# Epsilon sums to GpSimd, weighing to ScalarE, another order round the second highway layer and on the DMA queues

## The chip, the cores and the metric

The kernel runs on one core of a Trainium2 chip. The metric is the device time of one execution in microseconds (us). Five engines work side by side, each in the order of its own instruction stream: TensorE (PE, with its weight loads PEld), VectorE (DVE), ScalarE (ACT), GpSimd (POOL) and SyncE (SP), which here only issues transfers. They meet at semaphores alone.

## The reference

A small tower of two blocks on 64 images with 36 positions each, width 128, all in float32:

```
x  = patches @ w.T + b                        # 2304 tokens, 768 -> 128
x  = x + LN(x)-fed relative-position attention (8 heads, 64 tokens per sequence), then x + LN(x)
# second block, attention part (no maximum over scores but softmax):
for i in range(2):                            # two highway layers
    t = relu(x @ tW[i] + tb[i]);  c = sigmoid(x @ cW[i] + cb[i])
    x = t * c + x * (1 - c)
A   = relu(x @ a1 + (x @ a2).T + (x * a3) @ x.T + ab)
att = softmax(A) @ x
y   = gates of [x0, att], added to the stream
# then LN, 8-head attention within an image, LN, a router over 8 experts, expert FFN (gelu), residual
```

Each layer norm needs (x - mean) * (variance + 1e-5) ** -0.5.

## The kernel before, in words

The program has three blocks with a barrier between them. `block0` (L210) embeds 18 tiles of 128 tokens and does the first attention. `block1` (L664) does the second block's attentions on 22 groups of 108 tokens (3 images). `block2` (L1193) routes, sorts the tokens by expert with indirect transfers and runs the experts; the change does not touch it.

In `block0` and `block1` each engine runs a software pipeline. `pipeline` (L93) gets a list of (stage, lag) written out by hand; in step k the engine does, in the order of the list, each stage for the tile or group k - lag. The first and last steps are unrolled, the middle (L306 and L731) is a loop of two steps per turn. So the order of the list is the order of the engine's queue, and an instruction that waits holds up everything behind it. Most buffers are pairs, chosen by the parity of the tile; `reused` waits until the tile two back has been read. `done` waits for a producer. PSUM banks are shared by several users in a fixed turn (`USERS`, L308 and L733), and `last_read` (L113) waits for the turn before.

Block 0. ScalarE issues the loads of patches (L463). PE embeds (L374), VectorE adds the bias, makes mean and variance with BN_STATS and BN_AGGR (L581, L583) and adds epsilon (L586), GpSimd raises to the power -0.5 (`root`, L533), VectorE normalises (L591). PE turns and projects, ScalarE copies. The relative shift of the position scores goes through DRAM: ScalarE copies bd out of PSUM (L473), SP writes it to DRAM (L344), waits until it has landed (L345), and reads it back shifted (L351); VectorE then adds it to the scores (L634) and takes maxima (L640). After softmax and output projection comes the second norm (L650 to L657, `root2` L538) and h2, which SP stores (L357). SP's list is `shift_back` with lag 3, then `store` with lag 6. GpSimd's `keys` (L541) spreads k into kb; in its call for tile 2 it first issues the one load of all of block 1's weights w1 (L545), two loads of masks and one of zero rows.

Block 1, for one group: first moments (L1099), x0 = normed tokens (L1062), turned by PE and copied to x0T. `highway` on PE (L841, L842) makes two products in one bank; `highway` on ScalarE (L976, L978) makes relu and gate (a tanh) of it; `differ` on GpSimd (L808) makes mix = relu - x; `blend` (L1076) and `highway` (L1085) on VectorE make x1T, and with layer two x2T. VectorE's `weigh` (L1092) makes aT = x2T * a3 + a2. `gram` on PE (L908 to L916) sums three products in a bank: masks, x2T with a1, and aT with x2T. Then `gate_scores` (gm, L1143), `gate_maxima` (gneg), ScalarE's `gate_exp` (ge), VectorE's sums and gp (L1154 to L1164), PE's turning of gp, `gather` (L851), `gates` (L867, L868), y, and `third_residual` (L1135). The moments of the fourth layer give x4 (L1168), x4T, and q, k, v. `copy(kS, ...)` on ScalarE and `keys` on GpSimd (kb, L818, 128x432) feed the scores (L927); VectorE takes maxima (L1180), ScalarE eight exponentials (L967), PE turns them and multiplies by v (L903), VectorE divides, PE projects out, `fourth_residual` makes y5 and its moments, `norm5` nb, which PE turns (`turn("n", ...)`) for the router's logits.

The three `moments` calls of a step (L1045 to L1056) end with the addition of epsilon on VectorE (L1054), and three `root` stages on GpSimd (L796 to L802) make rstd0, rstd4 and rstd5.

Of the kernel before, what the change touches and what calls it, by code (L numbers as in the profile page):

```python
# [24 lines left out]
ALU = mybir.AluOpType  # L25
# [17 lines left out]
SLOTS = SLOT_TILES * P  # L43

# [165 lines left out]
def block0(nc, ctx, sem, banks, bank01, W, col, row, w, w1, cols, bias_rows, patches, weights, weights1,  # L210
           columns, rows, weights_in, weights1_in, stored, bd_dram, hs_dram, zeros, pads_zero, image_masks):
    def sb(name, shape, dt=F32):
        return ctx.enter_context(nc.sbuf_tensor(name, shape, dt))
# [42 lines left out]
    half_pow = sb("half_pow", [P, 1])  # L256

# [75 lines left out]
    def _(sp):  # L333
# [26 lines left out]
        pipeline(sp, [(shift_back, 3), (store, 6)], TILES, *LOOP)  # L360
# [200 lines left out]
    def _(dve):  # L561
# [13 lines left out]
        def embedded(t):  # L575
# [71 lines left out]
        def first_residual(t):  # L647
# [16 lines left out]
def block1(nc, ctx, sem, banks, V, col, row, Wident, w_head_mask, sent, h_all, xb_all, n_all, lg_all, hs_dram, stored,  # L664
# [17 lines left out]
    pow_col = sb("pow_col", [P, 1])  # L682
    half_bias = sb("half_bias", [P, 4])
# [105 lines left out]
    def _(pool):  # L789
        nc.gpsimd.memset(half_col[:, :], 0.5).then_inc(s["consts"], 1)  # L790
        nc.gpsimd.memset(pow_col[:, :], -0.5).then_inc(s["consts"], 1)
        nc.gpsimd.memset(v17[0][:, :, :], 1.0).then_inc(s["consts"], 1)
        nc.gpsimd.memset(v17[1][:, :, :], 1.0).then_inc(s["consts"], 1)
        pool.wait_ge(s["consts"], 4)
# [26 lines left out]
        def add_bo(t):  # L821
# [5 lines left out]
            (differ(2, relu2, x1T, mix2, "x2_done"), 3), (keys, 5), (root(5, ve5, rstd5, "nb_done"), 8),  # L827
            (root(4, ve4, rstd4, "x4_done"), 4), (differ(1, relu1, x0T, mix1, "x1_done"), 2), (add_bo, 5),
            (root(0, ve0, rstd0, "x0_done"), 0)],
            GROUPS, *LOOP)  # L830
    @block.tensor
    def _(pe):
        pe.wait_ge(weights1_in, 48)
        pe.wait_ge(s["consts"], 6)
# [73 lines left out]
        def gram(t):  # L908
            done(pe, "aT_done", t)
# [4 lines left out]
            nc.tensor.matmul(out, x2T[t.par][:, :], col("a1").broadcast_to([P, G]), start=False, stop=False)  # L914
            nc.tensor.matmul(out, aT[t.par][:, :], x2T[t.par][:, :], start=False, stop=True)\
# [24 lines left out]
        def project_turned(user, weights, now):  # L940
# [11 lines left out]
            (turn("x4", x4, "x4_done", "x4T_done"), 3), (gather, 2), (highway(1, x1T, "x1_done"), 1),  # L952
            (project_turned("k", "Wk", "k_done"), 3), (turn("n", nb, "nb_done", "nT_done"), 7), (gates, 2),
# [5 lines left out]
    def _(act):  # L959
        act.wait_ge(s["halves"], 6)  # L960
        act.wait_ge(s["consts"], 6)
# [44 lines left out]

        def gate_exp(t):
# [5 lines left out]
        def values(t):  # L1013
# [6 lines left out]
            (copy(kS, AT["k"][:, 0:G], "k_done", "kb_done", "k_copied", bias=col("bk1")), 3), (gates, 2),  # L1020
            (exponentials, 4), (copy(x0T, AT["x0"][:, 0:G], "x0T_done", "yT_done", "x0T_copied"), 0), (gate_exp, 1),
# [522 lines left out]
```

## Time and profile before

| | |
|---|---|
| median of 3 runs | 517.02 us (515.9 to 517.76) |
| the profiled execution: its own time, its span | 516.81 us, 514.7 us |
| busy in the span: PE, DVE, ACT, POOL | 394.4 us, 312.8 us, 299.7 us, 172.1 us |
| block 0, about | 0 to 158 us |
| block 1, about | 160 to 408 us |
| block 2, about | 410 us to the end |

The span is that of the instructions on the chip; some 2 us of the execution lie round it. The page also shows the granted clock of PE in 40 slices, tenths of full speed: it falls to 5 where a block fills or empties. Times in a row of the order of time are from the start of the span.

### The profile page before, as it was taken

To read this page: it belongs to the slowest core of one execution; us is meant where nothing else is said; L and a number is where in the kernel's file an instruction comes from. 1 tells how busy PE (TensorE), PEld (TensorE's weight loads), DVE (VectorE), ACT (ScalarE), POOL (GpSimd) and SP (SyncE) were. 2 spreads that over 40 slices of the span, in tenths; PEclk is the share of its full clock that TensorE was granted. 3 is DMA by queue.
4 is the path that set the end of the run, shared out by engine and by line. 5 is a ranking of instruction groups with operands and counts; after the bars stand their busy time and mean duration, and the time that the engine had idled before them with its cause. 6 is when DMAs were issued, how large, how long until landed. Compare 5 with 4: busy or idle time off the path is not lost. (4 is left out here: it accounts for less than half of the span.)

```text
span 514.7 us, 12165 instructions
## 1 busy us (share of the span) xinstructions
PE 394.4 (77%) x2998; PEld 314.3 (61%) x2999; DVE 312.8 (61%) x1132; ACT 299.7 (58%) x994; POOL 172.1 (33%) x270
## 2 busy tenths in 40 slices
PE   4795999999761588999889889889998410099991
PEld 4564767666441466777677677677776310099991
DVE  2344676676663466798888888888875350035551
ACT  1463767777640245788777778778787200067770
POOL 1241323323211122343343343434332037524452
PEclk9977999999955556899999999999999655589996
DMA  5564665655412970000000000000000002223330
GB/s 175 194 219 118 189 189 178 185 173 153 135 35 63 371 297 7 4 15 11 15 15 9 9 17 9 9 17 9 9 18 20 13 29 89 77 69 94 101 88 26
DMA packets 45520, 44.44 MB, mean 86 GB/s; under 512 B 22840, under 2 KB 39052, under 8 KB 45040
## 3 DMA queue, kind: packets, MB, share of 16 engines
q1 hardware_dynamic: 40448, 31.33, 20.3%
q10 hardware_dynamic: 2592, 7.08, 4.3%
q0 software_dynamic: 2448, 5.65, 3.4%
q8 instruction: 14, 0.23, 0.2%
q14 instruction: 18, 0.15, 0.1%
HBM read 27.05 MB, written 17.90 MB: 87 GB/s over the span
## 5 line engine op out<-in xcount | busy, mean ns | idle before, releaser
L800 POOL TENSOR_TENSOR rstd<-ve,pow_col 108x1 f32<-108x1 f32 x66 | 37.0, 561 | 120.6 <-DVE ve L1054 120.6
L480 ACT ACTIVATE ex<-s,less 128x64 f32<-128x64 f32 x144 | 36.3, 336 | 17.8 <-DVE less L640 16.6
L967 ACT ACTIVATE ex<-bank,less 108x108 f32<-108x108 f32 x176 | 44.4, 361 | 0.4 <-DVE less L1180 0.4
L374 PE MATMUL bank<-w,patch 128*128 128x128 f32 x216 | 31.9, 303 | 11.2 <-DMA patch<-patches 5.6
L976 ACT ACTIVATE relu<-bank,cols 128x108 f32<-128x108 f32 x44 | 15.4, 350 | 40.8 <-PE bank L842 40.8
L903 PE MATMUL bank<-v,pT 108*108 108x68 f32 x352 | 36.4, 257 | 0.7 <-ACT pT L992 0.7
L1275 POOL DMA_INDIRECT out<-res,to x25 | 24.0, 959 | 38.3 <-DVE res L1452 36.1
L1363 ACT ACTIVATE hT<-bank,first_w 128x128 f32<-128x128 f32 x100 | 28.5, 368 | 13.9 <-PE bank L1324 13.9
L903 PEld LDWEIGHTS bank<-v,pT 108*108 108x108 f32 x352 | 35.3, 176 | 0.9 <-ACT pT L992 0.9
L374 PEld LDWEIGHTS bank<-w,patch 128*128 128x128 f32 x216 | 28.6, 212 | 11.7 <-issue 5.9
L634 DVE TENSOR_TENSOR s<-bank,bs 128x512 f32<-128x512 f32 x18 | 12.5, 692 | 36.1 <-DMA bs<-bd_dram 36.0
L1317 PE MATMUL bank<-w,nt 128*128 128x128 f32 x25 | 7.5, 301 | 34.9 <-DMA nt<-sorted_dram 34.9
L1356 ACT ACTIVATE t2T<-bank,cols 128x128 f32<-128x128 f32 x25 | 11.6, 465 | 37.7 <-PE bank L1317 37.5
L1436 DVE COPY first_w<-W_sb 128x516 f32 x25 | 10.8, 430 | 35.9 <-ACT hT L1363 33.6
L538 POOL TENSOR_TENSOR rstd<-ve,half_pow 128x1 f32<-128x1 f32 x18 | 9.9, 548 | 67.0 <-DVE ve L657 67.0
L1324 PE MATMUL bank<-t2T,first_w 128*128 128x128 f32 x200 | 29.1, 292 | 0.1
L1268 POOL DMA_INDIRECT sorted_dram<-sent,slot x22 | 21.6, 980 | 19.3 <-issue 19.3
L1339 PE MATMUL bank<-W_sb,hT 128*128 x200 | 27.4, 280 | 0.4 <-ACT hT L1363 0.4
L1324 PEld LDWEIGHTS bank<-t2T,first_w 128*128 128x128 f32 x200 | 25.9, 202 | 2.0 <-issue 0.8
L533 POOL TENSOR_TENSOR rstd<-ve,half_pow 128x1 f32<-128x1 f32 x18 | 9.9, 551 | 49.0 <-DVE ve L586 49.0
L1317 PEld LDWEIGHTS bank<-w,nt 128*128 128x128 f32 x25 | 3.7, 149 | 35.3 <-issue 34.9
L1339 PEld LDWEIGHTS bank<-W_sb,hT 128*128 128x128 f32 x200 | 24.3, 192 | 0.8 <-issue 0.6
(202 smaller groups left out, 1200.2 us busy)
## 6 DMA issues: line engine op xcount, KB each, us to landing
bd_dram<-bd SPq DMA_DIRECT2D x18, 508.0 KB, 2.8
patch<-patches ACTq DMA_DIRECT2D x18, 384.0 KB, 3.2
bs<-bd_dram SPq DMA_DIRECT2D x36, 128.0 KB, 3.1
sorted_dram<-empty SPq DMA_DIRECT2D x1, 3225.0 KB, 15.3
W_sb<-W SPq DMA_DIRECT2D x1, 2064.0 KB, 18.4
W_sb<-W SPq DMA_DIRECT2D x1, 2048.0 KB, 22.1
rest<-sorted_dram SPq DMA_DIRECT2D x25, 65.0 KB, 1.8
nt<-sorted_dram SPq DMA_DIRECT2D x25, 64.0 KB
```

What stands on the lines that cost most here:

```text
L374: mm = nc.tensor.matmul(AT["embed"][:, 0:P], patch[t.par][:, c * P:(c + 1) * P], W("tok", c * P, (c + 1) * P), start=(c == 0), stop=(c == ...
L480: e = nc.scalar.activation(ex[t.par][:, h * IMAGES:(h + 1) * IMAGES], s1[t.par][:, h, :], ACT.Exp, bias=less[t.par][:, h:h + 1])
L634: nc.vector.tensor_tensor(s1[t.par][:, :, :].rearrange("p (b h) j -> p b (h j)", b=2), AC[:, :, 0:HALF * IMAGES], bs[t.par][:, :].rearrang ...
L800: nc.gpsimd.tensor_tensor(rstd[t.par][:, :], ve[t.par][:, :], pow_col[0:G, :], ALU.pow)\
L903: mm = nc.tensor.matmul(T[0:G, b, at:at + FOUR], pT[t.par][:, h, :], v17[t.par][:, b * HALF:(b + 1) * HALF, :].rearrange("p h d -> p (h d) ...
L967: e = nc.scalar.activation(ex[t.par][:, h, :], S[0:G, h // HALF, (h % HALF) * G:(h % HALF + 1) * G], ACT.Exp, bias=less[t.par][:, h:h + 1])
L976: nc.scalar.activation(relu[t.par][:, :], at[:, 0:G], ACT.Relu, bias=col(f"tb{k}"))
L1268: pool.indirect_dma_start(out=sorted_dram, out_offset=bass.IndirectOffsetOnAxis(ap=slot[0:rows, g:g + 1], axis=0), in_=sent[0:rows, g, :], ...
L1275: pool.indirect_dma_start(out=out, out_offset=bass.IndirectOffsetOnAxis(ap=to[t.par][:, 0:1], axis=0), in_=res[t.par][:, :], in_offset=Non ...
L1324: mm = nc.tensor.matmul(HT[t.par][:, c * P:(c + 1) * P], first_w[t.par][:, c * P:(c + 1) * P], tT[t.par][:, :], start=True, stop=True)
L1339: mm = nc.tensor.matmul(YB[t.par][:, 0:P], hT[t.par][:, c * P:(c + 1) * P], W2_sb[:, bass.ds(e * FF + c * P, P)], start=(c == 0), stop=(c ...
L1363: g = nc.scalar.activation(hT[t.par][:, c * P:(c + 1) * P], HT[t.par][:, c * P:(c + 1) * P], ACT.Gelu_apprx_tanh, bias=first_w[t.par][:, F ...
```

## The change

- Block 0 and block 1: VectorE no longer adds epsilon. GpSimd does it, in a `tensor_tensor` with a column of 1e-5, just ahead of the power, and waits for the aggregate instead of ve.
- Block 0: w1 is loaded in five parts of columns, one in each of the calls of `keys` for tiles 0 to 4; the masks and the zero rows follow in the call for tile 5 (it was all in the call for tile 2). SP's list is `store` with lag 7, then `shift_back` with lag 3.
- Block 1: `weigh` moves from VectorE to ScalarE, between its gates and the exponentials. `gram` waits for x2T first and for aT only ahead of its third product.
- Block 1, orders: on GpSimd `keys` stands ahead of the second `differ`, and `root(0)` follows it (it was the last of a step; its lag goes from 0 to 1, which is the same turn one place later). On PE the projection k and the turning of nb stand ahead of the second highway layer. On ScalarE the copy of kS stands ahead of the second highway layer (it was the first of the next step). On VectorE blend and highway of layer two stand ahead of the scale of x0.

```diff
-        pipeline(sp, [(shift_back, 3), (store, 6)], TILES, *LOOP)
+        pipeline(sp, [(store, 7), (shift_back, 3)], TILES, *LOOP)
...
         def root(t):
+            pool.wait_ge(mv_done, t.n + 1)
+            after(pool, xn_done, t.n - 1)
+            nc.gpsimd.tensor_tensor(ve[t.par][:, :], mv[t.par][:, 1:2], eps[:, :], ALU.add).then_inc(ve_done, 1)
             pool.wait_ge(ve_done, t.n + 1)
-            after(pool, xn_done, t.n - 1)
             nc.gpsimd.tensor_tensor(rstd[t.par][:, :], ve[t.par][:, :], half_pow[:, :], ALU.pow).then_inc(rstd_done, 1)
...
         def keys(t):
 
-            if isinstance(t.n, int) and t.n == 2:
-
-                pool.dma_start(w1[:, :], weights1).then_inc(weights1_in, 16)
+            if isinstance(t.n, int) and t.n < W1_PARTS:
+
+                part = slice(t.n * WIDTH_W1 // W1_PARTS, (t.n + 1) * WIDTH_W1 // W1_PARTS)
+                pool.dma_start(w1[:, part], weights1[:, part]).then_inc(weights1_in, 16)
+            if isinstance(t.n, int) and t.n == W1_PARTS:
                 at = AT_W1["member"][0]
                 for b in range(2):
...
-            dve.wait_ge(mv_done, t.n + 1)
-            after(dve, rstd_done, t.n - 1)
-            nc.vector.tensor_scalar(ve[t.par][:, :], mv[t.par][:, 1:2], EPS, None, ALU.add).then_inc(ve_done, 1)
...
-        def root(k, ve, rstd, used):
+        def root(k, mv, ve, rstd, used):
             def stage(t):
+                done(pool, f"mv{k}_done", t)
+                reused(pool, used, t)
+                nc.gpsimd.tensor_tensor(ve[t.par][:, :], mv[t.par][:, 1:2], eps[0:G, :], ALU.add)\
+                  .then_inc(s[f"ve{k}_done"], 1)
                 done(pool, f"ve{k}_done", t)
-                reused(pool, used, t)
                 nc.gpsimd.tensor_tensor(rstd[t.par][:, :], ve[t.par][:, :], pow_col[0:G, :], ALU.pow)\
...
         pipeline(pool, [
-            (differ(2, relu2, x1T, mix2, "x2_done"), 3), (keys, 5), (root(5, ve5, rstd5, "nb_done"), 8),
-            (root(4, ve4, rstd4, "x4_done"), 4), (differ(1, relu1, x0T, mix1, "x1_done"), 2), (add_bo, 5),
-            (root(0, ve0, rstd0, "x0_done"), 0)],
+            (keys, 5), (differ(2, relu2, x1T, mix2, "x2_done"), 3), (root(0, mv0, ve0, rstd0, "x0_done"), 1),
+            (root(5, mv5, ve5, rstd5, "nb_done"), 8), (root(4, mv4, ve4, rstd4, "x4_done"), 4),
+            (differ(1, relu1, x0T, mix1, "x1_done"), 2), (add_bo, 5)],
...
         def gram(t):
-            done(pe, "aT_done", t)
+            done(pe, "x2_done", t)
             bank_read(pe, "gram", t)
...
             nc.tensor.matmul(out, x2T[t.par][:, :], col("a1").broadcast_to([P, G]), start=False, stop=False)
+            done(pe, "aT_done", t)
             nc.tensor.matmul(out, aT[t.par][:, :], x2T[t.par][:, :], start=False, stop=True)\
...
-            (turn("x4", x4, "x4_done", "x4T_done"), 3), (gather, 2), (highway(1, x1T, "x1_done"), 1),
-            (project_turned("k", "Wk", "k_done"), 3), (turn("n", nb, "nb_done", "nT_done"), 7), (gates, 2),
+            (turn("x4", x4, "x4_done", "x4T_done"), 3), (gather, 2), (project_turned("k", "Wk", "k_done"), 3),
+            (turn("n", nb, "nb_done", "nT_done"), 7), (highway(1, x1T, "x1_done"), 1), (gates, 2),
...
+        def weigh(t):
+            done(act, "x2_done", t)
+            reused(act, "gram_done", t)
+            nc.scalar.activation(aT[t.par][:, :], x2T[t.par][:, :], ACT.Identity, scale=col("a3"), bias=col("a2"))\
+              .then_inc(s["aT_done"], 1)
...
         pipeline(act, [
-            (copy(kS, AT["k"][:, 0:G], "k_done", "kb_done", "k_copied", bias=col("bk1")), 3), (gates, 2),
-            (exponentials, 4), (copy(x0T, AT["x0"][:, 0:G], "x0T_done", "yT_done", "x0T_copied"), 0), (gate_exp, 1),
+            (gates, 2), (weigh, 1), (exponentials, 4), (copy(x0T, AT["x0"][:, 0:G], "x0T_done", "yT_done", "x0T_copied"), 0), (gate_exp, 1),
...
+            (copy(kS, AT["k"][:, 0:G], "k_done", "kb_done", "k_copied", bias=col("bk1")), 2),
             (highway(1, relu2, gate2, "x2_done"), 0),
...
-            (maxima, 5), (scale(x0, lambda t: h_all[:, t.n, :], 0, mv0, rstd0, "x0T_done", "x0_done"), 0),
-            (blend(2, mix2, gate2, mixb2), 2), (highway(2, x1T, mixb2, x2T, "gram_done", "x2t_done"), 2), (weigh, 2),
+            (maxima, 5), (blend(2, mix2, gate2, mixb2), 2),
+            (highway(2, x1T, mixb2, x2T, "gram_done", "x2t_done", "aT_done"), 2),
+            (scale(x0, lambda t: h_all[:, t.n, :], 0, mv0, rstd0, "x0T_done", "x0_done"), 0),
```

`W1_PARTS` is 5. `root2` and `moments` change as `root` and the first norm do; a memset and the counts that others wait for follow.

## Rows read from the trace of the kernel before

**Rows 1.** Busy time by stretch: length, PE, PEld, DVE, ACT, POOL, clock, DMA share, GB/s
```profile
163.60:212.90 49.30, 36.58 (x168) 28.27 (x168) 28.66 (x101) 20.96 (x75) 13.04 (x25) 0.58 0.51 188
212.90:376.50 163.60, 149.66 (x1184) 121.86 (x1185) 140.30 (x516) 127.32 (x458) 64.76 (x117) 1.00 0.04 12
```

**Rows 2.** Order of time, VectorE, weighing of group 4 and of group 21
```profile
212.48 0.34 DVE L1092 TENSOR_SCALAR aT<-x2T,cols 128x108 f32<-128x108 f32 x1
...
376.49 0.33 DVE L1092 TENSOR_SCALAR aT<-x2T,cols 128x108 f32<-128x108 f32 x1
```

**Rows 3.** Waits of PE, 212.9 to 376.5 us: total us, times, longest
```profile
PE bank L841 <- DVE x1T L1085: 8.4, 14, 0.9
PE bank L913 <- DVE aT L1092: 3.5, 15, 0.4
PE bank L883 <- DVE gp L1164: 1.3, 5, 0.3
```

**Rows 4.** Order of time, VectorE, in a steady step
```profile
294.62 0.18 DVE L1051 BATCH_NORM_AGGREGATE mv<-stats 108x2 f32<-108x6 f32 x1
294.84 0.15 DVE L1054 TENSOR_SCALAR ve<-mv 108x1 f32<-108x1 f32 x1
294.95 0.27 DVE L1076 SCALAR_TENSOR_TENSOR mixb<-gate,mix 128x108 f32<-128x108 f32 x1
295.25 0.27 DVE L1085 SCALAR_TENSOR_TENSOR x1T<-mixb,x0T 128x108 f32<-128x108 f32 x1
...
297.91 0.86 DVE L1085 SCALAR_TENSOR_TENSOR x2T<-mixb,x1T 128x108 f32<-128x108 f32 x1
298.80 0.34 DVE L1092 TENSOR_SCALAR aT<-x2T,cols 128x108 f32<-128x108 f32 x1
299.05 0.26 DVE L1104 SCALAR_TENSOR_TENSOR rx<-tr,x0T 128x108 f32<-128x108 f32 x1
```

**Rows 5.** Order of time, VectorE, four of the 18 additions of shifted scores
```profile
24.98 0.69 DVE L634 TENSOR_TENSOR s<-bank,bs 128x512 f32<-128x512 f32 x1 [5.87 <-DMA bs<-bd_dram]
...
43.20 0.69 DVE L634 TENSOR_TENSOR s<-bank,bs 128x512 f32<-128x512 f32 x1 [7.77 <-DMA bs<-bd_dram]
...
57.39 0.69 DVE L634 TENSOR_TENSOR s<-bank,bs 128x512 f32<-128x512 f32 x1 [1.26 <-DMA bs<-bd_dram]
...
119.59 0.69 DVE L634 TENSOR_TENSOR s<-bank,bs 128x512 f32<-128x512 f32 x1 [0.99 <-DMA bs<-bd_dram]
```

**Rows 6.** DMA issues: count, KB each, median us to landing
```profile
w<-weights POOLq DMA_DIRECT2D x1, 1283.5 KB, 7.0
```

**Rows 7.** Order of time, GpSimd: w1's issue; mix2, kb and a root in a steady step
```profile
28.46 0.78 POOL L545 DMA_DIRECT2D w<-weights  x1
...
297.06 0.41 POOL L808 TENSOR_TENSOR mix<-relu,x1T 128x108 f32<-128x108 f32 x1
297.63 1.01 POOL L818 TENSOR_TENSOR kb<-kS,in_half 128x432 f32<-128x432 f32 x1 [0.16 <-ACT kS L986]
298.60 0.57 POOL L800 TENSOR_TENSOR rstd<-ve,pow_col 108x1 f32<-108x1 f32 x1
```

**Rows 8.** Order of time, ScalarE: a bd copy of block 0, the steady step
```profile
130.73 1.00 ACT L473 ACTIVATE bd<-bank 128x1016 f32<-128x1016 f32 x1
...
295.03 0.26 ACT L986 ACTIVATE x4T<-bank 128x108 f32<-128x108 f32 x1
...
296.56 0.34 ACT L978 ACTIVATE gate<-bank,half_bias 128x108 f32<-128x108 f32 x1
297.12 0.36 ACT L986 ACTIVATE kS<-bank,cols 128x108 f32<-128x108 f32 x1
```

**Rows 9.** Order of time, PE, second highway layer in a steady step
```profile
286.19 0.47 PE L841 MATMUL bank<-x1T,w 128*128 128x108 f32 x2 [0.92 <-DVE x1T L1085]
```

**Rows 10.** Order of time, SP, block 0: a store and the transfer behind it
```profile
131.88 1.16 SPq L357 DMA_DIRECT2D hs_dram<-h  x2
133.08 1.29 SPq L344 DMA_DIRECT2D bd_dram<-bd  x1
```

More of the change, by code:

```diff
@@ L43 @@
 SLOTS = SLOT_TILES * P
+W1_PARTS = 5
 AT_H, AT_WEIGHT, AT_TOKEN = P, 2 * P, 2 * P + 1
@@ L256, in block0 @@
     half_pow = sb("half_pow", [P, 1])
+    eps = sb("eps", [P, 1])
     patch_in = [sem("patch_in_even"), sem("patch_in_odd")]
@@ L525, in _ @@
         nc.gpsimd.memset(half_pow[:, :], -0.5).then_inc(half_pow_set, 1)
+        nc.gpsimd.memset(eps[:, :], EPS).then_inc(half_pow_set, 1)
         for p in range(2):
             nc.gpsimd.memset(vv[p][:, :, :, :], 0.0).then_inc(ones_set, 1)
-        pool.wait_ge(half_pow_set, 1)
+        pool.wait_ge(half_pow_set, 2)
         def root(t):
+            pool.wait_ge(mv_done, t.n + 1)
+            after(pool, xn_done, t.n - 1)
+            nc.gpsimd.tensor_tensor(ve[t.par][:, :], mv[t.par][:, 1:2], eps[:, :], ALU.add).then_inc(ve_done, 1)
             pool.wait_ge(ve_done, t.n + 1)
-            after(pool, xn_done, t.n - 1)
             nc.gpsimd.tensor_tensor(rstd[t.par][:, :], ve[t.par][:, :], half_pow[:, :], ALU.pow).then_inc(rstd_done, 1)
         def root2(t):
+            pool.wait_ge(mv2_done, t.n + 1)
+            after(pool, nrm_done, t.n - 1)
+            nc.gpsimd.tensor_tensor(ve2[t.par][:, :], mv2[t.par][:, 1:2], eps[:, :], ALU.add).then_inc(ve2_done, 1)
             pool.wait_ge(ve2_done, t.n + 1)
-            after(pool, nrm_done, t.n - 1)
             nc.gpsimd.tensor_tensor(rstd2[t.par][:, :], ve2[t.par][:, :], half_pow[:, :], ALU.pow)\
@@ L682, in block1 @@
     pow_col = sb("pow_col", [P, 1])
+    eps = sb("eps_", [P, 1])
     half_bias = sb("half_bias", [P, 4])
@@ L832, in _ @@
     def _(pe):
-        pe.wait_ge(weights1_in, 48)
-        pe.wait_ge(s["consts"], 6)
+        pe.wait_ge(weights1_in, 16 * (W1_PARTS + 2))
+        pe.wait_ge(s["consts"], 7)
         def highway(k, xin, x_name):
@@ L960, in _ @@
         act.wait_ge(s["halves"], 6)
-        act.wait_ge(s["consts"], 6)
+        act.wait_ge(s["consts"], 7)
         def exponentials(t):
@@ L1033, in _ @@
     def _(dve):
-        dve.wait_ge(weights1_in, 48)
+        dve.wait_ge(weights1_in, 16 * (W1_PARTS + 2))
         for i, name in enumerate(("cb0", "cb1", "frb", "ffb")):
@@ L1042, in _, with moments @@
         nc.vector.tensor_scalar(bq_scaled[:, :], col("bq1"), SCALE, None, ALU.mult).then_inc(s["halves"], 1)
-        dve.wait_ge(s["consts"], 6)
-        def moments(k, src, stats, mv, ve):
+        dve.wait_ge(s["consts"], 7)
+        def moments(k, src, stats, mv):
             def run(t):
@@ L1051, in run @@
                 nc.vector.bn_aggr(mv[t.par][:, :], stats[t.par][:, :]).then_inc(s[f"mv{k}_done"], 1)
-                done(dve, f"mv{k}_done", t)
-                reused(dve, f"rstd{k}_done", t)
-                nc.vector.tensor_scalar(ve[t.par][:, :], mv[t.par][:, 1:2], EPS, None, ALU.add)\
-                  .then_inc(s[f"ve{k}_done"], 1)
             return run
@@ L1087, in highway @@
             return stage
-        def weigh(t):
-            done(dve, "x2_done", t)
-            reused(dve, "gram_done", t)
-            nc.vector.tensor_scalar(aT[t.par][:, :], x2T[t.par][:, :], col("a3"), col("a2"), ALU.mult, ALU.add)\
-              .then_inc(s["aT_done"], 1)
         def first_moments(t):
@@ L1098, in first_moments @@
                 dve.wait_ge(loaded, 32)
-            moments(0, h_all[:, t.n, :], stats0, mv0, ve0)(t)
+            moments(0, h_all[:, t.n, :], stats0, mv0)(t)
         def first_part(t):
```

10 lines of the change are left out of this document (4 added, 6 removed).

## The prediction

> **What bounds the kernel now.** I read the page first, then busy times by stretch, then the waits and the order of time of each engine in one steady step of the second attention. The page says PE is busy 77% of the span, but an average over three stages decides nothing. The stretches [rows 1] split the second attention in two. From 163.6 to 212.9 us it fills: the granted clock is 0.58 of 2.4 GHz, so mostly the 1.2 GHz level. From 212.9 to 376.5 us it runs steadily at the full level; that stretch lies between the weighings of group 4 and group 21 [rows 2], so it is 17 steps of 163.6 / 17 = 9.62 us.
>
> In this stretch PE waits in only three places: 8.4 us for x1T, 3.5 us for aT, 1.3 us for gp, all for VectorE [rows 3]. That is 13.2 us, 0.78 a step. What is left, (163.6 - 13.2) / 17 = 8.85 us a step, is PE's own work: 149.7 busy over 17 steps is 8.80 [rows 1]. VectorE shows 8.25 busy a step, but its instructions follow each other with nothing but hand-overs of some hundredths between them [rows 4], so its real step is the 9.62. So VectorE sets the pace, PE stands 0.78 behind it, and **PE's 8.85 is the floor**. No relief of VectorE can give more than 13.2 us in the steady stretch.
>
> The first block has another loss. VectorE adds the shifted scores when they are back from DRAM. It does so at 24.98, then 43.20 after 7.77 us of idleness, then 57.39 and 119.59 [rows 5]. The last two are 9 steps apart: 6.91 a step. From 24.98 to 57.39 four steps take 32.4 where 27.6 would do: 4.8 us too much. The third round trip shared the DMA engines with one 1283.5 KB load of w1, 7.0 us to landing [rows 6].
>
> **Part by part.** *Epsilon.* VectorE loses three additions a step. In time order an aggregate starts at 294.62, the addition at 294.84, the next at 294.95 [rows 4]: the pair takes 0.33, and without the addition I take 0.13, so 0.20 each, 0.6 a step. GpSimd gains three additions of one column. No row shows one: nothing below, the one-column root above with 0.57. The line through mix (108 columns, 0.41) and kb (432 columns, 1.01) gives 0.41 - 108 x 0.60/324 = 0.21, and I take 0.2 [rows 7]. GpSimd is busy 64.8 / 17 = 3.8 us a step [rows 1], so 0.6 fits. Latency from aggregate to rstd is 0.05 to 0.1 longer; scale4 and norm5 have most of a step of VectorE work or a few tenths in front, so zero to 0.1 a step.
>
> *Weighing.* aT starts at 298.80 and the next instruction at 299.05: 0.25 leaves VectorE [rows 4]. ScalarE takes some 0.36, as the kS copy of the same shape does [rows 8]; between nothing and twice that it makes no difference, for ScalarE is busy 127.3 / 17 = 7.5 a step [rows 1] and stays below 8.85. What is queued behind weigh there is the row of eight exponentials: they would start 0.36 later, but kS has left the place ahead of them with 0.36 too, so they start when they did. Gram's first two matmuls no longer wait for aT, only the third does.
>
> *Order round the second highway.* PE waits 0.92 for x1T at 286.19 [rows 9], while projection k and the turning of nb stand behind; now they stand in front and fill about 0.3 of it. kS is then copied ahead of relu2 instead of behind the gates, and kb runs up to 1.5 us earlier. So up to 0.59 more leaves VectorE. On GpSimd keys now stands ahead of differ2: gate2 ends at 296.56 + 0.34 = 296.90 [rows 8], kS may be ready at about 296.1 and kb end at 297.1, so mix2 starts at 297.1, as now (297.06). root0 comes behind it with 0.2 + 0.55, and VectorE's scale of x0, now behind x2T, may wait 0.3 for it.
>
> VectorE's step becomes 9.62 - 0.6 - 0.25 - 0.59 + 0.3 = 8.5, below PE's 8.85. **PE becomes the bound.** Not every wait goes, since VectorE is only 0.35 ahead on average and its orders are fixed. I leave 0.2 of wait a step: (0.78 - 0.2) x 17 = 9.9 us gained, between 1.4 (the port rival) and 13.2.
>
> *Filling.* Six groups go through one long chain at the low clock. The first gram gains the two matmuls ahead of aT and the root that stood ahead of mix2 (0.55), the later ones part of their aT waits, at most the 0.5 to 0.9 that aT and two slow matmuls take. I take 0.6 for each of five: 3.0 us, from 1 to 6; more if denser work brings the high clock sooner. Emptying, 376.5 to 410 us: zero, with 0.1 for each of the last roots either way.
>
> *w1 in five parts.* Each is 257 KB, issued before one of the first five keys, and costs GpSimd 0.78 at issue [rows 7] if it costs what the whole does; kb has more than that ahead of content. The bytes are the same, but no round trip meets all of them. Two ends: all of the 4.8 comes back, or each part lengthens its own round trip by a fifth of 7.0, 1.4 us, and nothing comes back, -2.2. I take 1.3 of added waiting on the first trips, on which PE waits anyway: 3.5 us gained. The masks and the zero rows, now at the sixth group, are 0.3 MB and meet one trip of a steady step, with under 1 us.
>
> *Stores first on SP.* h2's store was issued from 131.88 to 133.04, and bd, copied by 131.73 [rows 8], went out at 133.08 [rows 10]. A store of the step before needs no wait, so bd goes out some 1.1 us sooner. In steady steps of block 0 PE is the bound and this buys nothing. In the last two, with no patches left, it does: 1.1 us. h2's buffers get free one step later but are still a step ahead. Memsets and changed counts: zero, beside the barrier.
>
> **Sum**: 9.9 + 3.0 + 3.5 + 1.1 = 17.5 us off the profiled execution's 516.8 gives 499.3. That execution stands 0.2 under the median of the runs, 517.0, so 499.5.
>
> **The port, rule against row.** With kb beside x2T the second operand's instruction took 0.86 instead of 0.27 and with the one-column root at 298.60 beside aT at 298.80 the weighing took its usual 0.34 [rows 4, 7]. So the long GpSimd operation blocks and the one-column one does not, and I charge the added additions nothing on VectorE. The Trainium skill, SBUF — State Buffer, "Who interferes with whom", says a GpSimd instruction that reads SBUF holds the shared pair for its whole length against a VectorE instruction with two SBUF inputs. By that rule each added addition could hold VectorE up for its length, which is the next case; for kb the trace agrees.
>
> **Rivals.** *The port moves the stall.* kb moved into other two-operand instructions (x1T, mixb1) keeps the 0.59, and each new addition stalls VectorE 0.2: VectorE 9.62 - 0.85 + 0.6 + 0.1 = 9.5, the steady gain is 1 to 2 us, the rest 7.6: about 508. For it: kb 0.3 earlier than I place it would meet x1T. Against it: root beside aT. Chance 0.17. *All waits go*: 13.2 steady, filling 6 with an earlier high clock, 4.8 and 1.1: 25 us, 492. Chance 0.15. *Keys ahead of differ2 makes it slower.* mix2 is on the way to x2T and gram, and keys with 1.0 us is now before it. If kS came as late as today (297.12 to 297.48 [rows 8]), mix2 would start at 298.5 instead of 297.06, 1.4 us a step later. In 22 steps that is 31 us, less the 17.5: 530. It decides against the change from where kS is over 0.8 us behind the time I gave it. Against it: x4T is copied at 295.03 [rows 8] and k then follows at once. Chance 0.05. *Nothing moves*: VectorE's relief turns into waits for root0, and the parts cost what the stall did: 515 to 518, chance 0.04.
>
> **Numbers.** My forecast has 0.59. Its own range, from the bounds of its terms, is 493 to 506. 490 to 510 takes in the port and most of the case with all waits gone. About 0.3%, 1.5 us, is what a measurement of this kernel tells from no change. Faster 0.91, same 0.03, slower 0.06.
>
> **What would show it.** Right: steps of 9.0 to 9.1 us between weighings; PE waits under 4 us in 17 steps; x2T at 0.27; kb ending before mix2, and mix2 no later than 0.1 behind gate2's end; VectorE with some idle time before x (root0); additions on GpSimd near 0.2; no score addition idle over 4 us after the first; bd out within 0.1 of its copy in the last steps. Wrong: x2T or mixb still at 0.86 or 0.90, the additions on GpSimd near 0.5, VectorE without idle time, or mix2 behind a late kb.

## The result, and the profile after

| | before | after |
|---|---|---|
| median of the runs, us | 516.72 (515.9 to 517.76, 4 runs) | 502.69 (496.66 to 506.7, 4 runs) |
| ratio, with its 95% interval | | 0.969 [0.960, 0.978] |
| profiled execution / its span, us | 516.8 / 514.7 | 496.66 / 494.9 |
| start to 18th addition of shifted scores | 146.21 | 141.96 |
| from there to x2T of group 0 | 26.71 | 25.83 |
| filling, x2T of group 0 to group 4 | 39.26 | 36.07 |
| steady, x2T of group 4 to group 21 (17 steps) | 163.41 | 153.84 |
| x2T of group 21 to the end | 139.11 | 137.20 |

The changed kernel is faster. The profiled execution was the fastest of its four; a repeat on another chip gave 501.29 against 515.21, and both pairs of medians say 14 us. The ratio leaves out the slow run of 506.7 us (granted clock 0.869), the median doesn't. The five stages are cut at instructions that both kernels have, so the differences add up: 4.25 + 0.88 + 3.19 + 9.57 + 1.91 = 19.8 us of span. Half of it is the steady stage. How much of the rest is the change and how much is this one execution, the experiments tell in part.

Busy time by stretch of the changed kernel, the filling and the steady stage (columns as in [rows 1]):

```profile
158.30:203.90 45.60, 32.95 (x161) 24.68 (x162) 22.66 (x84) 21.34 (x75) 14.44 (x35) 0.67 0.55 204
203.90:357.70 153.80, 149.79 (x1186) 123.17 (x1186) 120.79 (x451) 133.16 (x476) 74.20 (x167) 1.00 0.05 13
```

PE is busy 149.79 us, as in [rows 1], in a stretch 9.8 shorter. VectorE fell from 140.3 to 120.8, ScalarE took 5.8 more and GpSimd 9.4 more. Order of time on VectorE in one steady step:

```profile
291.29 0.18 DVE L1067 BATCH_NORM_AGGREGATE mv<-stats 108x2 f32<-108x6 f32 x1
291.49 0.27 DVE L1088 SCALAR_TENSOR_TENSOR mixb<-gate,mix 128x108 f32<-128x108 f32 x1
291.80 0.27 DVE L1097 SCALAR_TENSOR_TENSOR x1T<-mixb,x0T 128x108 f32<-128x108 f32 x1
...
292.73 1.06 DVE L1186 TENSOR_REDUCE less<-bank 108x8 f32<-108x864 f32 x1
294.03 0.27 DVE L1088 SCALAR_TENSOR_TENSOR mixb<-gate,mix 128x108 f32<-128x108 f32 x1 [0.24 <-POOL mix L817]
294.33 0.27 DVE L1097 SCALAR_TENSOR_TENSOR x2T<-mixb,x1T 128x108 f32<-128x108 f32 x1
294.75 0.35 DVE L1074 TENSOR_SCALAR x<-sent,mv,rstd 108x128 f32 x1
295.01 0.26 DVE L1110 SCALAR_TENSOR_TENSOR rx<-tr,x0T 128x108 f32<-128x108 f32 x1
```

x2T takes 0.27 where it took 0.86 [rows 4]. From the start of an aggregate to that of the next instruction it is 0.14 on average over the stage, where with the addition between them it was 0.34 (43 places in either kernel, those with no wait). Behind x2T stands the scale of x0, with no wait for its root. GpSimd in the same step:

```profile
292.63 0.91 POOL L827 TENSOR_TENSOR kb<-kS,in_half 128x432 f32<-128x432 f32 x1 [1.74 <-ACT kS L996]
293.53 0.41 POOL L817 TENSOR_TENSOR mix<-relu,x1T 128x108 f32<-128x108 f32 x1
293.90 0.19 POOL L806 TENSOR_TENSOR ve<-mv,eps_ 108x1 f32<-108x1 f32 x1
294.17 0.55 POOL L809 TENSOR_TENSOR rstd<-ve,pow_col 108x1 f32<-108x1 f32 x1
294.68 0.19 POOL L806 TENSOR_TENSOR ve<-mv,eps_ 108x1 f32<-108x1 f32 x1
294.95 0.73 POOL L809 TENSOR_TENSOR rstd<-ve,pow_col 108x1 f32<-108x1 f32 x1
```

kb now runs beside the maxima (less), a reduction, and neither is longer for it (less took 1.06 in the kernel before too). ScalarE in the same step:

```profile
291.38 0.26 ACT L996 ACTIVATE x4T<-bank 128x108 f32<-128x108 f32 x1 [0.24 <-PE bank L885]
...
292.20 0.35 ACT L996 ACTIVATE kS<-bank,cols 128x108 f32<-128x108 f32 x1 [0.34 <-PE bank L955]
...
293.11 0.34 ACT L988 ACTIVATE gate<-bank,half_bias 128x108 f32<-128x108 f32 x1
...
294.67 0.46 ACT L1020 ACTIVATE aT<-x2T,cols 128x108 f32<-128x108 f32 x1
```

kS is ready at 292.55, 0.9 ahead of gate2's end at 293.45, so kb is nearly through when mix2 can start (293.53, 0.08 behind gate2). Waits in the steady stage of the changed kernel (total us, times, longest):

```profile
DVE mixb L1088 <- POOL mix L817: 7.4, 15, 0.8
DVE mixb L1088 <- ACT gate L988: 2.9, 2, 1.4
DVE stats L1065 <- issue: 2.8, 13, 0.4
...
DVE x L1074 <- POOL rstd L809: 0.3, 1, 0.3
...
PEld bank L885 <- DVE x L1074: 3.9, 6, 0.6
```

VectorE now waits, and for mix2, not for a root. In the first attention, additions of shifted scores of the changed kernel, the first, second and fifth:

```profile
26.26 0.69 DVE L641 TENSOR_TENSOR s<-bank,bs 128x512 f32<-128x512 f32 x1 [6.87 <-DMA bs<-bd_dram]
31.11 0.69 DVE L641 TENSOR_TENSOR s<-bank,bs 128x512 f32<-128x512 f32 x1 [2.14 <-DMA bs<-bd_dram]
...
53.04 0.69 DVE L641 TENSOR_TENSOR s<-bank,bs 128x512 f32<-128x512 f32 x1 [2.21 <-DMA bs<-bd_dram]
```

The wait of 7.77 us in [rows 5] is gone; none after the first is over 2.5 up to here. But SyncE's queue near the end of the block, in the changed kernel, still shows this:

```profile
131.47 1.30 SPq L354 DMA_DIRECT2D bs<-bd_dram  x2
134.25 1.15 SPq L360 DMA_DIRECT2D hs_dram<-h  x2
135.44 0.58 SPq L347 DMA_DIRECT2D bd_dram<-bd  x1
```

bd was copied by 133.83 and went out at 135.44, 1.6 us later, behind a store that itself waited for h2. That is [rows 10] again.

### The profile page after: what moved, and what is told of

It reads as the page before. It is cut to its first block and busy times, and to the rows that moved or that the text cites. A ratio compares the mean times of both kernels' runs of the same rounds, so it can differ in the third digit from the quotient of the medians.

```text
span 494.9 us, 12093 instructions
## 1 busy us (share of the span) xinstructions
PE 387.4 (78%) x2998; PEld 310.1 (63%) x2999; DVE 280.7 (57%) x1008; ACT 306.9 (62%) x1016; POOL 193.7 (39%) x378
## 3 DMA queue, kind: packets, MB, share of 16 engines
q1 hardware_dynamic: 40448, 31.33, 21.6%
## 5 line engine op out<-in xcount | busy, mean ns | idle before, releaser
L809 POOL TENSOR_TENSOR rstd<-ve,pow_col 108x1 f32<-108x1 f32 x66 | 39.0, 591 | 5.2
L806 POOL TENSOR_TENSOR ve<-mv,eps_ 108x1 f32<-108x1 f32 x66 | 13.0, 197 | 65.0 <-DVE mv L1067 65.0
L912 PE MATMUL bank<-v,pT 108*108 108x68 f32 x352 | 37.4, 259 | 0.7 <-ACT pT L1002 0.7
L377 PE MATMUL bank<-w,patch 128*128 128x128 f32 x216 | 30.5, 294 | 8.6 <-DMA patch<-patches 6.8
L1363 ACT ACTIVATE t2T<-bank,cols 128x128 f32<-128x128 f32 x25 | 11.6, 465 | 37.9 <-PE bank L1324 37.8
L827 POOL TENSOR_TENSOR kb<-kS,in_half 128x432 f32<-128x432 f32 x22 | 19.9, 906 | 36.8 <-ACT kS L996 36.8
L377 PEld LDWEIGHTS bank<-w,patch 128*128 128x128 f32 x216 | 27.3, 203 | 9.4 <-DMA w<-weights 5.4
L641 DVE TENSOR_TENSOR s<-bank,bs 128x512 f32<-128x512 f32 x18 | 12.5, 692 | 36.1 <-DMA bs<-bd_dram 36.1
L1275 POOL DMA_INDIRECT sorted_dram<-sent,slot x22 | 21.6, 980 | 19.6 <-issue 19.6
L1088 DVE SCALAR_TENSOR_TENSOR mixb<-gate,mix 128x108 f32<-128x108 f32 x44 | 13.0, 296 | 22.7 <-POOL mix L817 16.2
```

What stands on the lines that cost most here:

```text
L377: mm = nc.tensor.matmul(AT["embed"][:, 0:P], patch[t.par][:, c * P:(c + 1) * P], W("tok", c * P, (c + 1) * P), start=(c == 0), stop=(c == ...
L827: nc.gpsimd.tensor_tensor(kb[t.par][:, :, :], over(kS[t.par][:, :], 1, HALF, [P, HALF, G]), over(in_half1[:, :], 2, G, [P, HALF, G]), ALU. ...
L912: mm = nc.tensor.matmul(T[0:G, b, at:at + FOUR], pT[t.par][:, h, :], v17[t.par][:, b * HALF:(b + 1) * HALF, :].rearrange("p h d -> p (h d) ...
L1275: pool.indirect_dma_start(out=sorted_dram, out_offset=bass.IndirectOffsetOnAxis(ap=slot[0:rows, g:g + 1], axis=0), in_=sent[0:rows, g, :], ...
```

## Experiments

Every kernel's trace is cut in the same way. "First" is from the first to the fifth addition of shifted scores, "then" from the fifth to the eighteenth, "filling" and "steady" as in the table above. The text of a stage is often the same in two kernels, and that gives its spread.

| kernel | first | then | filling | steady | time, us (ratio to before, 95%) |
|---|---|---|---|---|---|
| before | 32.41 | 88.82 | 39.26 | 163.41 | 516.72 |
| changed | 26.78 | 88.92 | 36.07 | 153.84 | 502.69 (0.969 [0.960, 0.978]) |
| a0 changed again | 27.49 | 88.86 | 36.76 | 153.83 | 501.29 (0.974 [0.972, 0.976]) |
| a1 w1's parts only | 27.98 | 92.03 | 36.61 | 163.29 | 513.90 (0.996 [0.993, 0.999]) |
| a2 w1 in one load | 32.75 | 88.93 | 37.23 | 153.82 | 504.13 (0.979 [0.976, 0.983]) |
| a3 old orders | 26.97 | 90.68 | 37.16 | 158.51 | 507.93 (0.989 [0.985, 0.993]) |
| b1 orders only | 31.75 | 88.56 | 38.33 | 159.45 | one run: 509.57 |
| b4 keys behind mix2 | 27.14 | 89.71 | 38.78 | 172.14 | one run: 519.99 |
| b5 epsilon on VectorE | 27.28 | 90.17 | 37.16 | 155.86 | one run: 503.40 |
| b6 weighing on VectorE | 29.11 | 90.64 | 34.51 | 155.96 | one run: 502.43 |
| c1 store at lag 8 | 26.96 | 87.37 | 37.15 | 153.83 | 499.05 (0.968 [0.962, 0.973]) |
| d1 loop written out | 28.27 | 88.23 | 38.63 | 151.17 | 499.84 (0.968 [0.965, 0.972]) |
| e1 old GpSimd order | 27.95 | 90.54 | 39.96 | 162.64 | one run: 514.29 |
| f1 c1 and d1 | 26.83 | 86.91 | 36.08 | 151.29 | 495.30 (0.959 [0.956, 0.961]) |

Where a kernel leaves the second attention alone, its steady stage repeats to 0.1 us (163.41 and 163.29; 153.84, 153.83, 153.82 and 153.83). So one run is enough for that column. The first attention and the filling don't repeat so well: the same text gave 88.2 to 90.7 in "then" (eight kernels) and 36.1 to 38.6 in filling (six).

**a0, the changed kernel again.** No edit.

> The changed kernel once more, to have its spread: its four runs so far go from 496.7 to 506.7 us, where the kernel before stays within 0.4%. Theory 1 (the parts of w1): if the spread comes from how transfers meet in block 0, the time of the last addition of shifted scores (141.96 in the trace so far) moves by several us between traces, and the steady step stays 9.05. Theory 2 (the clock while block 1 fills): the last addition stays within 1 us, and the way from it to the fifth x2T (61.9 us so far) moves. Median 500 to 504 by both.

501.29 us (500.6 to 502.06), and a steady stage of 153.83 against 153.84. The 496.66 of the first profile is not the kernel's usual time; the ratio is 0.974. The two profiles are 3.9 us of span apart, and no one stage has it: 1.9 lie ahead of the 18th addition (141.96 and 143.82), 0.7 in the filling, 1.4 behind the steady stage.

**a1, the parts alone, and a2, all but the parts.** a1 is the kernel before with the load of w1 cut in five:

```
-            if isinstance(t.n, int) and t.n == 2:
-                pool.dma_start(w1[:, :], weights1)...
+            if isinstance(t.n, int) and t.n < W1_PARTS:
+                part = slice(t.n * WIDTH_W1 // W1_PARTS, (t.n + 1) * WIDTH_W1 // W1_PARTS)
+                pool.dma_start(w1[:, part], weights1[:, part])...
```

> Kernel before, with w1 in five parts and nothing else. My theory: this alone is the 4.2 us by which the last addition of shifted scores came earlier, and the first addition comes 1.3 later: 512 to 513.5 us, ratio 0.992. Rival (the store order on SP gave part of it): 514 to 515. Rival (the spread of the changed kernel is in the parts): its runs differ by over 1%.

> Changed kernel, with w1 in one load before the third key as in the kernel before. My theory: block 0 loses the 4.2 us again, all else stays: 4 to 5 us over the changed kernel of the same call, one idle time near 8 us before an addition of shifted scores. Rival (spread from the parts): its runs agree within 0.4%.

The parts are worth 504.13 - 501.29 = 2.8 us in the changed kernel. In the one before they are worth 1.3 us by the medians and 0.4% (2 us) by the ratio, with an interval from 0.5 to 3.5 us. The theories had 4.2 and 4 to 5. The table says in part why it isn't more. "First" falls from 32.3 (before, b1, a2) to 27.5 (mean of the eleven with parts): 4.8 us, all of the loss named in the prediction. The first addition itself comes later, at 25.3 in those three and 26.8 in those eleven: 1.45 lost. And "then" rises from 88.8 to 90.0 (mean of the nine with parts and without the later store of c1): 1.2 lost, of which a1 with its 92.03 makes up a good part; without it the mean is 89.7, and the eight lie 2.5 apart. 4.8 - 1.45 - 1.2 = 2.1.

These are means, and the single pairs don't agree. In a1's profile the 18th addition comes at 146.50, no earlier than in the kernel before and b1 (146.21 and 145.29). In a2 it comes at 147.68, and at 144.1 on average in the eight that differ from it in block 0 by the parts alone. a2 is also 1.5 to 2.4 later than the kernel before and b1, though it has the epsilon additions of the first attention on GpSimd, so nothing shows a gain from moving those. Where the spread of the changed kernel comes from stays open: a1's ten runs lie 1.1% apart, as its rival has it, but a0's five, with the parts too, lie within 0.3%, and a2's four, without them, 0.7% apart.

a1 shows a second thing. Its second attention is the one before, instruction for instruction, yet its filling is 2.65 shorter. Busy time by stretch, x2T of group 3 to x2T of group 4, in the kernel before and then in a1:

```profile
201.10:212.20 11.10, 10.30 (x62) 8.48 (x62) 7.21 (x24) 7.18 (x27) 3.21 (x6) 0.69 0.03 7
```

```profile
201.00:209.70 8.70, 7.71 (x62) 6.30 (x63) 6.83 (x24) 6.83 (x26) 3.29 (x6) 1.00 0.03 9
```

The same 62 matmuls at a granted clock of 0.69 take 11.1 us, at 1.00 they take 8.7. The clock rose one step earlier. Which step it rises in is not set by the text of this stage alone. So of the 3.2 us that the two profiles show in the filling, up to 2.6 can be that.

**a3, the four orders as before.** The changed kernel with PE's, ScalarE's, VectorE's and GpSimd's lists of the second attention as before; epsilon stays on GpSimd and the weighing on ScalarE. **b1** is the other half: the kernel before with the four new lists alone.

> Changed kernel with the four orders of block 1 as before; epsilon stays on GpSimd and the weighing on ScalarE. My theory (kb beside x2T holds VectorE up): x2T takes 0.86 again, VectorE's step is 9.62 - 0.85 = 8.8 plus its edges, and since its wait chain to aT is 0.6 longer, the steady step is 9.3 to 9.4, 4 to 6 us over the changed kernel. Rival (PE's floor of 8.85 is all that counts, so the relief of 0.85 was enough): x2T 0.86 too, but the step 9.05 to 9.1 and the time within 1 us of the changed kernel but for the filling.

> The kernel before with the other four orders of the second attention alone; epsilon additions and the weighing stay on VectorE, w1 in one load. Read from the steady stage, x2T of group 4 to x2T of group 21 (17 steps: before 163.4, 9.61 a step; changed kernel 153.8, 9.05; changed kernel with the old orders 158.5, 9.32). Theory (VectorE's relief and PE's floor): kb lies beside no two-operand instruction of VectorE, so x2T takes 0.27 and mixb its usual time, which frees 0.6 a step; the epsilon additions still cost VectorE 0.6 and the weighing 0.25, so VectorE needs about 9.6 - 0.6 = 9.0 and sets the pace together with PE: 9.1 to 9.4 a step, 155 to 160 in all, and PE's waits are for x1T or aT. Rival (the terms add up freely): the old orders alone cost 4.7 of the 9.6, so the new orders alone give 163.4 - 4.7 = 158.7. Rival (orders are of use only once VectorE is lighter): 162 to 164.

158.5 and 159.45 are what the first theory of each has. From 163.4 the relief alone (a3) takes 4.9 and the orders alone (b1) 4.0; together 9.6. In b1 x2T takes 0.27 and PE's waits are mostly for x, x1T and gp, so the orders do by themselves what they are there for; the rival that they are of use only behind a lighter VectorE is out, and the sum of the two is near what both give.

**b4, keys put back behind mix2; e1, GpSimd's whole old order.** Both start from the changed kernel.

```
b4: (differ(2, ...), 3), (keys, 5), (root(0, ...), 1), (root(5, ...), 8), ...
e1: (differ(2, ...), 3), (keys, 5), (root(5, ...), 8), ..., (add_bo, 5), (root(0, ...), 0)
```

> The changed kernel with keys put back behind the mix of the second highway on GpSimd; all else stays. Theory: kb runs again right behind mix2, beside x2T or the moments, and holds a two-operand instruction of VectorE for about 0.6 (x2T near 0.86 instead of 0.27); VectorE goes to 8.9 to 9.1 a step, the steady stage to 9.15 to 9.35 a step (155.5 to 159). Rival: what VectorE still waits for in the changed kernel is mix2, which keys in front of it delays (mixb waits for mix 15 times, 7.4 us in all): without keys in front that wait goes and the stage shortens to PE's floor, 8.95 a step (152).

> The changed kernel with GpSimd's order in the second attention alone as before (mix2, keys, the roots 5 and 4, mix1, bo, and root0 last, a step earlier); PE's, ScalarE's and VectorE's orders as changed. With all four orders old the steady stage took 158.5, with keys behind mix2 and root0 still right behind keys 172.1, with the change 153.8. Theory: what costs with keys behind is both kb beside mixb or x2T (0.6 a step) and root0 behind kb (0.4 of wait before x); with root0 last only the first is left: 9.3 to 9.4 a step, 158 to 160. Rival: keys behind mix2 is what costs, wherever root0 stands: 168 to 172.

Both theories were too low, b4's by far: 172.1 where 155.5 to 159 was expected and 162.6 where 158 to 160 was, that is 1.08 and 0.52 a step more than the change. The rivals (152 for b4, 168 to 172 for e1) are refuted with them. Order of time on GpSimd in b4:

```profile
298.03 0.41 POOL L817 TENSOR_TENSOR mix<-relu,x1T 128x108 f32<-128x108 f32 x1 [2.33 <-ACT gate L988]
298.41 0.91 POOL L827 TENSOR_TENSOR kb<-kS,in_half 128x432 f32<-128x432 f32 x1
299.27 0.22 POOL L806 TENSOR_TENSOR ve<-mv,eps_ 108x1 f32<-108x1 f32 x1
299.56 0.59 POOL L809 TENSOR_TENSOR rstd<-ve,pow_col 108x1 f32<-108x1 f32 x1
```

and on VectorE:

```profile
298.54 0.90 DVE L1088 SCALAR_TENSOR_TENSOR mixb<-gate,mix 128x108 f32<-128x108 f32 x1 [0.61 <-POOL mix L817]
299.47 0.27 DVE L1097 SCALAR_TENSOR_TENSOR x2T<-mixb,x1T 128x108 f32<-128x108 f32 x1
300.19 0.35 DVE L1074 TENSOR_SCALAR x<-sent,mv,rstd 108x128 f32 x1 [0.45 <-POOL rstd L809]
```

mixb starts 0.13 behind kb's start and ends 0.12 behind its end: it takes 0.90 instead of 0.27. The Trainium skill, SBUF — State Buffer, "Who interferes with whom", says that a VectorE instruction with two inputs in SBUF contends with a GpSimd instruction that reads SBUF for a pair of ports that is an exclusive lock. Here the trace agrees, with mixb ending 0.12 behind kb. Then the scale of x0 waits 0.45 for a root that stands behind kb, and with it rx, yT and PE's turning of them. In e1 root0 is back at the end of the list. The wait before x is gone and half of the loss with it; mixb still takes 0.90 in each of the 17 steps of the stage. So with the new lists elsewhere kb behind mix2 costs 0.5 a step, and root0 behind kb another 0.6 (1.08 - 0.52). That e1 (162.6) is worse than a3 (158.5), where all four lists are old, stays open. It isn't the hold by kb: in a3 too, one of mixb and x2T takes 0.86 to 1.02 in 16 of the 17 steps. What differs is the lists of PE, ScalarE and VectorE. PE's in e1 has projection k and the turning of nb ahead of the second highway layer; that this delays gate2 and gives nothing back while kb is late would fit, but no run separates the three. It does show that these three new lists without GpSimd's are worse than none.

**b5 and b6, one operation put back each.** b5 has the three epsilon additions of the second attention on VectorE again, b6 the weighing, right behind x2T.

> The changed kernel with the three epsilon additions of the second attention back on VectorE (first attention's stay on GpSimd). Theory: VectorE gets 0.2 back for each, 0.6 a step, from 8.5 to 9.1: just above PE's 8.85, and its waits of the changed kernel are partly taken up: 9.15 to 9.35 a step, 155.5 to 159. Rival (PE is the bound and the additions are hidden): 9.05 to 9.1, 153.8 to 154.7, nothing.

> The changed kernel with the weighing of x2T back on VectorE, right behind x2T; ScalarE has 0.46 less. Theory: VectorE gets 0.25 back, 8.5 to 8.75, still under PE's 8.85: 9.05 to 9.15 a step, 153.8 to 155.5; aT comes sooner, as no hand-over to ScalarE lies before it. Rival (every tenth on VectorE counts, since its order is fixed and it stands behind waits each step): 9.3 a step, 158.

155.86 and 155.96: each is worth 2.0 to 2.1 us, 0.12 a step, though the additions are 0.6 of VectorE's time a step and the weighing 0.25. In b5 part of them lies in the wait for mix2, which falls from 7.4 us to 3.4. That is what the theory of b5 has (155.5 to 159), and refutes its rival that the additions are hidden. For b6 I had too little (153.8 to 155.5), since four of the five written-out steps go from 8.85 to 8.94 up to 9.02 to 9.09; why they do, with VectorE's busy time still under PE's, stays open. Its filling was the shortest of all, so the whole time of its one run (502.43) shows nothing for the weighing.

**c1, the store one tile older.**

```
-        pipeline(sp, [(store, 7), (shift_back, 3)], TILES, *LOOP)
+        pipeline(sp, [(store, 8), (shift_back, 3)], TILES, *LOOP)
```

> The changed kernel with SyncE's list in the first attention as (store, 8), (shift_back, 3). With lag 7 ahead of lag 3 the queue still issues shift n, store n-3, shift n+1, as before the change, and in its trace the store at 134.25 us waits for h2 and the next bd goes out 1.6 us after it was copied. With lag 8 the store is one tile older. Theory: bd then goes out within 0.1 us of its copy in the last steps, and the 1.1 us of my prediction appear there: additions of shifted scores 15 to 17 in 11.4 instead of 12.5, 500.2 in place of 501.3. Rival: h2 has two buffers and the older store frees them a step later, or PE is the bound in these steps too: within 0.5 us of the changed kernel, or slower by as much as second_residual then waits for a buffer, up to 1.5 us.

SyncE's queue in c1, near the end of the block:

```profile
125.28 1.30 SPq L354 DMA_DIRECT2D bs<-bd_dram  x2
126.62 1.27 SPq L360 DMA_DIRECT2D hs_dram<-h  x2
127.94 0.59 SPq L347 DMA_DIRECT2D bd_dram<-bd  x1
```

The store goes out right behind the transfer ahead of it, with no wait for h2, and bd at 127.94 right behind its copy (126.82 + 1.01 = 127.83). Over tiles 6 to 15, counted from 0, bd goes out on average 0.42 us behind the end of its copy in the kernel before, 0.64 in the changed one and 0.04 in c1. In the last steps it isn't so: bd of the last tile goes out 1.51 behind its copy in c1, since the issue of the store (1.28) fell just ahead of it, and the last two steps take 12.9 against 12.7. In f1, below, which has the same block 0, that bd is 0.25 late, and the two steps take 11.5, near the theory's 11.4.

Most of the gain is in the steps before. From the fifth to the fifteenth addition c1 and f1 take 67.9 and 68.1, and the eight changed kernels with lag 7 take 68.4 to 70.4 (mean 69.5); from there to the 18th they take 19.5 and 18.8 against 19.7 to 21.0 (mean 20.2). By the medians c1 is 2.2 us faster than a0, by the ratios 0.7%, which is 3.4 us, with intervals of half a per cent on either side. That an earlier bd buys nothing in the steady steps of the first attention was wrong, as these two kernels show; by which way it acts there stays open.

**d1, the second attention's loop written out.**

```
-    LOOP = (5, GROUPS // 2)
+    LOOP = (10, GROUPS // 2)
```

> The changed kernel with the second attention's loop made one turn long (steps 20 and 21; the twelve of before become two): the same order, with constants in place of registers. In the changed kernel the steps written out take 8.85 to 8.94 and those of the loop 9.05 and 9.25 in turn. Theory (register arithmetic and loads in the instruction streams cost PE 0.2 to 0.4 a step): steps 10 to 19 go to 8.9, x2T of group 4 to group 21 takes 151.2 instead of 153.8, 2.6 us gained. Rival 1 (the 0.3 comes from VectorE's wait for mix2): unchanged, 153.8. Rival 2 (more program text has to be fetched): waits named issue grow on some engine, 154 to 158.

One turn of two steps is still a loop. The steady stage takes 151.17, as the first theory has it; its steps take 8.84 to 8.99, but for one of 9.21. The whole is 1.5 us below a0 by the medians and 3 us by the ratios. Waits of VectorE in d1's steady stage:

```profile
DVE mixb L1088 <- POOL mix L817: 11.4, 15, 0.8
DVE mixb L1088 <- ACT gate L988: 2.9, 2, 1.4
...
DVE stats L1065 <- issue: 0.4, 1, 0.4
```

The waits for nothing that the profile shows, ahead of stats, fall from 2.8 to 0.4, and PE's loads no longer wait for x. The wait for mix2 has grown to 11.4 us and costs nothing, since PE is the bound: rival 1 is out. Most of the change's own gain lies in the steps of the loop too. In the kernel before, the five written-out steps of the steady stage take 8.98 on average and the twelve of the loop 9.88; in the changed kernel 8.89 and 9.12. That is 0.76 x 12 = 9.1 of the 9.6 us in the loop and 0.5 outside. But that 9.1 isn't shown to be a cost of the loop: in the kernel before the two kinds of step have unequal work. VectorE is busy 7.7 us in a written-out one and 8.5 in one of the loop, since the first and the last steps lack stages of the others. So the gain lies where VectorE had its full work, which fits the prediction's mechanism. Order of time on VectorE, one loop step of the kernel before:

```profile
282.53 0.27 DVE L1154 CUSTOM_DVE_ANT_0 gx<-ge,w 108x108 f32<-108x108 f32 x1 [0.47 <-issue]
...
283.51 0.57 DVE L1062 TENSOR_SCALAR nb<-y,mv,rstd 108x128 f32<-108x128 f32 x1
```

The longer steps of the loop, 10.4, alternate with 9.4. The one shown has this wait of 0.47 ahead of gx, and nb then meets mix1 on GpSimd (283.58, 0.41); a step of 9.4 has neither. What would have become of the kernel before with its loop written out wasn't tried, and its five lighter steps don't tell.

**f1, c1 and d1 together.**

> The changed kernel with both edits that helped: the store at lag 8 and the second attention's loop one turn long. They lie in different stages, so theory: the first attention's additions 4 to 17 take 87.4 as with lag 8 (changed kernel 88.9), the second attention's steady stage 151.2, and the time is 499.05 - 2.6 = 496.4. Rival (what one gives, the other takes, as the granted clock in between depends on when the dense work begins): 499 to 500, as either alone.

495.30 us (493.88 to 497.69), where 496.4 was expected: both gains add up. It is 6.0 us below a0 by the medians, on another chip, 1.6% by the ratios, and 21.6 below the kernel before (516.92 on its chip), the fastest of all.

## Why the prediction held, and which steps of it failed

499.5 was forecast, 502.69 and 501.29 were measured: 17.5 us of gain against 14. The bound passed to PE, as the likeliest case had it. By its steps:

- **PE's floor of 8.85**: right. The written-out steps take 8.85 to 8.94, most of d1's 8.84 to 8.87, and PE's busy time didn't move.
- **VectorE's terms**: without the epsilon addition it is 0.14 from an aggregate to the next instruction and not 0.34, so 0.20 each, as taken. From x2T to the next scale it is 0.42 instead of 0.89 + 0.25, so the weighing and kb together free 0.72 where I took 0.84. What each is worth in time is less, 0.12 a step for the first two, since PE is the bound.
- **x waits 0.3 for root0**: wrong. 0.3 us in 17 steps, not in each. The wait is for mix2, 0.4 a step, and it is the slack that VectorE has.
- **0.2 of wait a step left, 9.9 gained**: the size was right (9.57), the cause wrong, and that is luck. The rest above 8.85 comes from the steps of the loop, 9.12, as d1 shows. And the 9.62 of VectorE, which I took for one step, was a mean over 8.98 in the lighter written-out steps and 9.88 in the loop; the wait ahead of gx I missed by reading one step of the shorter kind.
- **kS early, kb through before mix2**: right, 0.9 ahead of gate2. b4 shows that the order, root0's place behind keys with it, was worth more than its 0.59, 1.08 a step: the rival that keys ahead of differ2 makes the kernel slower had the sign the wrong way round.
- **The port against the added additions**: the row was right. At 293.90 and 294.68 they lie beside mixb and x, which keep 0.27 and 0.35. The rival that the additions stall VectorE is refuted with it. It is GpSimd that pays: the root beside x, rx and yT takes 0.73 and not 0.55.
- **Additions on GpSimd 0.2**: 0.197 on average over 66 of them in the changed kernel's page. Weighing on ScalarE 0.36: 0.46 to 0.48.
- **Filling, 3.0**: mis-sized. 0.9 before the first x2T is there in every kernel with both halves of the change. From group 0 to 4, kernels with the whole second attention changed take 37.0 on average (six, 36.1 to 38.6), those without any of it 37.9 (39.26 and 36.61): 0.9, less than the clock's own spread of 2.6. Together 1.8, of which the second half isn't shown.
- **w1's parts, 3.5**: mis-sized, 2.1 by the stages, 2.8 by the medians in the changed kernel and 1.3 in the one before. The 4.8 and the 1.3 of lost first trips were right (4.8 and 1.45). Missed was the 1.2 lost in the steps after, as far as it is more than spread.
- **Stores first on SyncE, 1.1**: this step failed. Lag 7 ahead of lag 3 issues shift n, store n-3, shift n+1, and so does lag 6 behind lag 3. The store stayed as young as it was, and waited for h2 as before. c1, with lag 8, is what I had credited the change with; it brings 2 to 3, and more in the steady steps (1.5 by the means), where I had given nothing, than in the last three (1.0).
- **Emptying, zero**: 138.4 on average for the six against 139.3 for the two. Under 1 us, within what these kernels spread (137.2 to 139.6).

Put together: 2.1 + 0.9 + 0.9 + 9.6 + 0.9 = 14.4 us, beside the 14.0 of the medians. The second 0.9 (filling) and the last (emptying) are inside what like kernels spread, so that the sum comes so near is in part chance.

## What to carry to other kernels

Write the order of a queue out for three turns before crediting a new lag with anything: a list of (stage, lag) pairs can be turned round without moving an instruction against another. Price a long GpSimd operation by what it lies beside, not by its length: one place in a list cost 0.5 to 1.1 us a step here, and a reduction beside it cost nothing. Where part of a pipeline is written out and part is a loop, take the step times of both before taking a mean, and their busy times too: the written-out steps at the edges can hold less work, and the loop can have a cost of its own (2.7 us of 154 here).

## What was not expected of the hardware

- A loop step of the same instructions takes 0.2 to 0.4 us more than a written-out one in the changed kernel (9.05 and 9.24 in turn against 8.85). d1 confirms it: with ten of the twelve written out, 2.7 us go.
- With the same matmuls and the same text of the stage, the granted clock reached 1.00 one step of the filling earlier or later, 2.65 us of difference between the kernel before and a1.
- nb<-y,mv,rstd, which reads one tile and two columns, took 0.57 in the kernel before in the five steps where mix1 on GpSimd started 0.07 behind it, and 0.34 in the others of the stage. So it isn't only VectorE's instructions with two tiles that GpSimd's hold up. The Trainium skill, SBUF — State Buffer, "Who interferes with whom", counts tensor_scalar among the operations that can take both port pairs, and the trace agrees. It also says that whoever issues first gets the pair. Here the starts in the trace say otherwise: nb started first and was the one held up, mix1 keeping its 0.41.
- In the kernel before, mixb started 0.05 to 0.07 behind kb in seven steps of the steady stage and kept its 0.27; the x2T behind it took 0.86. In three steps of the filling it started 0.13 behind kb and took 0.90, as in b4. So which of two near starts is held up, the order of the starts doesn't tell when they lie under 0.1 us apart.
- Two neighbours on GpSimd of one column each, an addition and a root, take 0.19 and 0.55. The root takes 0.73 beside x, rx and yT in 15 steps of the steady stage, and 0.55 beside mixb and x2T, which have two tiles as rx and yT have. Why stays open.
